# Cross-attention block: the first two chunks of queries are opened together

## What was changed

FIRST and SECOND leave the loop over phases and get an order of their own on every engine. SECOND's queries and stack lie in the two halves of `h`, which are not used so early. SECOND's scores for the maxima are made half at a time among FIRST's core, and SECOND's core runs beside FIRST's tail. The transfers that build the stacks are issued from the queues of SyncE, ScalarE and GpSimd, and the row maxima go out in 8 transfers, one for each pair of heads, in place of one; this holds in all chunks. The cast of the weights Wo, W1 and W2 moves from ScalarE to GpSimd; the low parts of the keys and of FIRST's queries move from VectorE to GpSimd, and SECOND's normalisation from VectorE to ScalarE. The dummy transposes within FIRST's core are gone, and 8 stand before its first pair. In the core of the diff, the order for VectorE (`save_o` to `residual_lo`) and for TensorE (`keep_busy` to `turn_residual`) are whole:

```diff
-            for p in (0, 1):
-                phase((0, p), p)
...
+            def stack_maxima(c):
+                sp.wait_ge(S["mt_ready"], upto(c, 1, 1))
+                for g in range(NP):
+                    sp.dma_start(f32(query_rows(c)[3:P:HALF, g, :]), f32(neg_max_t[g:H:NP, :])
+                                 ).then_inc(max_row_loaded[g], 16)
...
-                sp.wait_ge(S["mt_ready"], upto(front, 1, 1))
-                sp.dma_start(f32(q_stack[3:P:8, :, :]), f32(neg_max_t[:]).unsqueeze(1).broadcast_to([H, NP, C])
-                             ).then_inc(S["q_stack_loaded"], 16)
-
-            part2(None, FIRST, None, True)
+                stack_maxima(front)
+
+            sp.wait_ge(S["pick_spread"], 1)
+            sp.wait_ge(S["kd_hi_ready"], KT)
+            stack_keys(sp, 0, 0, "k_rows_loaded")
+            stack_keys(sp, 1, 0, "k_rows_loaded")
+            sp.wait_ge(S["q_zeroed"], 1)
+            sp.wait_ge(S["q_hi_ready"], upto(FIRST, KT, KT))
+            stack_queries(sp, FIRST, 0, 0, "q_stack_loaded")
+            sp.wait_ge(S["q_first_lo_ready"], KT)
+            stack_queries(sp, FIRST, 1, 1, "q_stack_loaded")
+            stack_maxima(FIRST)
+
+            sp.wait_ge(S["q_stack_loaded"], queries_loaded(FIRST))
+            sp.wait_ge(S["h_zeroed"], 1)
+            sp.wait_ge(S["q_hi_ready"], upto(SECOND, KT, KT))
+            stack_queries(sp, SECOND, 0, 0, "q_stack_loaded")
+            sp.wait_ge(S["q_lo_ready"], lows(SECOND, KT))
+            stack_queries(sp, SECOND, 1, 1, "q_stack_loaded")
+            stack_maxima(SECOND)
+            sp.wait_ge(S["x2_ready"], upto(FIRST, 2, 2))
+            sp.dma_start(xs[0][:], x_d[2]).then_inc(x_loaded[0], 16)
+            part2(SECOND, (1, 0), FIRST, True)
+
...
-                pool.tensor_tensor(dst, raw, hi, ALU.subtract).then_inc(S[done], 1)
+            def split_weight(w, raw, name):
+                pool.wait_ge(S[name + "_loaded"], 16)
+                pool.tensor_copy(w[0][:], raw).then_inc(S[name + "_hi_ready"], 1)
+                pool.wait_ge(S[name + "_hi_ready"], 1)
+                pool.tensor_tensor(w[1][:], raw, f32(w[0][:]), ALU.subtract).then_inc(S[name + "_lo_ready"], 1)
...
+            for t in range(KT):
+                pool.wait_ge(S["q_full_ready"], t + 1)
+                pool.tensor_tensor(qt[1][:, t, :], f32(qt[1][:, t, :]), f32(qt[0][:, t, :]),
+                                   ALU.subtract).then_inc(S["q_first_lo_ready"], 1)
+            split_weight(wo, wo_raw, "wo")
+            pool.wait_ge(S["k_rows_loaded"], 2 * QPT * 16)
+            pool.wait_ge(S["k_rest_loaded"], QPT * 16)
             choose_keys(0)
             pool.wait_ge(S["rows_loaded"], 32)
             add_bo(FIRST)
-            lo(w1[1][:], w1_raw, f32(w1[0][:]), "w1_hi_ready", "w1_lo_ready")
-            lo(w2[1][:], w2_raw, f32(w2[0][:]), "w2_hi_ready", "w2_lo_ready")
+            pool.wait_ge(S["h_zeroed"], 1)
+            pool.wait_ge(S["q_hi_ready"], upto(SECOND, KT, KT))
+            stack_queries(pool, SECOND, 2, 0, "q_rest_loaded")
+            split_weight(w1, w1_raw, "w1")
             add_bo(SECOND)
+            split_weight(w2, w2_raw, "w2")
+
...
+            act.wait_ge(S["mean_rstd_ready"], 1)
+            normalise((0, 1))
+            query_hi(FIRST, AB_BANKS, 1)
+            for t in range(KT):
+                act.activation(f32(qt[1][:, t, :]), AB_BANKS[t], ACT.Identity, bias=q_bias[:, t:t + 1]
+                               ).then_inc(S["q_full_ready"], 1)
+            normalise((2, 3))
+            keep_values(0)
+            turned_hi(SECOND, CD_BANKS)
+            act.wait_ge(S["q_zeroed"], 1)
+            act.wait_ge(S["q_hi_ready"], upto(FIRST, KT, KT))
+            stack_queries(act, FIRST, 2, 0, "q_stack_loaded")
+            keep_values(2)
+            act.wait_ge(S["v_set"], 1)
+            act.wait_ge(S["v_ready"], 2)
+            place_values(0)
+            query_hi(SECOND, CD_BANKS, 0)
...
+            exponentials(FIRST, range(1))
+            query_hi(SECOND, CD_BANKS, 1)
+            exponentials(FIRST, range(1, NP))
+            for j in (2, 3):
+                act.wait_ge(S["pv_ps"], upto(FIRST, QT, j + 1))
+                act.activation(o_raw[:, j, :], BANK[AB[j % 2]], ACT.Copy).then_inc(S["o_first_ready"], 1)
+
+            exponentials(SECOND, range(0, 2))
+            outputs_hi(FIRST)
+            exponentials(SECOND, range(2, NP))
+            residual_hi(FIRST)
...
+            save_o(FIRST, 0)
+            for n in range(6):
+                half_max(n)
+            save_o(FIRST, 1)
+            for n in range(6, 16):
+                half_max(n)
+            dve.wait_ge(S["mt_ps"], upto(SECOND, 1, 1))
+            dve.tensor_copy(neg_max_t[:], BANK["C"][0:H, :]).then_inc(S["mt_ready"], 1)
+
+            for q in range(QT):
+                divide(FIRST, q)
+            outputs_lo(FIRST)
+            save_o(SECOND, 0)
+            residual(FIRST)
+            save_o(SECOND, 1)
+            save_o(SECOND, 2)
+            residual_lo(FIRST)
+
+            save_o(SECOND, 3)
+            divide(SECOND, 0)
+            divide(SECOND, 1)
+            stats_of((1, 0))
+            mean_var((1, 0))
+            divide(SECOND, 2)
+            divide(SECOND, 3)
+            split_h(FIRST, 0)
+            outputs_lo(SECOND)
+            normalise((1, 0))
+            split_h(FIRST, 1)
+            residual(SECOND)
+            for k in range(KT):
+                turned_lo((1, 0), TURNED, k)
+            for t in range(KT):
+                queries_lo((1, 0), PROJ, t)
+            find_max((1, 0), 0)
+            split_h(FIRST, 2)
+            for q in range(1, QT):
+                find_max((1, 0), q)
+            turned_max((1, 0))
+            residual_lo(SECOND)
...
+            def half_score(n):
+
+                s, a = n // 2, n % 2
+                if s == 0:
+                    pe.wait_ge(S["q_lo_ready"], lows(SECOND, a + 1))
+                elif a == 0:
+                    pe.wait_ge(S["half_max_ready"], s)
+                else:
+                    pe.wait_ge(S["max_ready"], QT * KT + s)
+                score(SECOND, CD_BANKS[a][:, 0:HPT // 2 * NK], s % QT, s // QT, a
+                      ).then_inc(S["half_ps"] if a == 0 else S["s_ps"], 1)
...
+            keep_busy(PAIR[0][:, 0, :], 8)
+            pair_scores(FIRST, 0)
+            pair_scores(FIRST, 1)
+            for n in range(3):
+                project_part(SECOND, CD_BANKS, 1, n)
+            pair_scores(FIRST, 2)
+            pair_scores(FIRST, 3)
+            values(FIRST, 0)
+            for n in range(4):
+                half_score(n)
+            pair_scores(FIRST, 4)
+            pair_scores(FIRST, 5)
+            half_score(4)
+            half_score(5)
+            values(FIRST, 1)
+            for n in range(6, 10):
+                half_score(n)
+            pair_scores(FIRST, 6)
+            pair_scores(FIRST, 7)
+            values(FIRST, 2)
+            half_score(10)
+            half_score(11)
+            values(FIRST, 3)
+            for n in range(12, 16):
+                half_score(n)
+            turn_max(SECOND, BANK["C"])
+
+            for q in range(QT):
+                turn_o(FIRST, q)
+            pair_scores(SECOND, 0)
+            pair_scores(SECOND, 1)
+            turn_outputs(FIRST)
+            pair_scores(SECOND, 2)
+            pair_scores(SECOND, 3)
+            values(SECOND, 0)
+            project_o(FIRST, 0)
+            pair_scores(SECOND, 4)
+            pair_scores(SECOND, 5)
+            values(SECOND, 1)
+            project_o(FIRST, 1)
+            pair_scores(SECOND, 6)
+            pair_scores(SECOND, 7)
+            turn_residual(FIRST)
+            values(SECOND, 2)
+
+            up_tile(FIRST, 0)
+            values(SECOND, 3)
+            up_tile(FIRST, 1)
+            turn_o(SECOND, 0)
+            turn_o(SECOND, 1)
+            up_tile(FIRST, 2)
+            turn_o(SECOND, 2)
+            turn_o(SECOND, 3)
+            turn_outputs(SECOND)
+            up_tile(FIRST, 3)
+            project_o(SECOND, 0)
+            project_o(SECOND, 1)
+            for k in range(KT):
+                turn_x((1, 0), TURNED, k)
+            up_tile(FIRST, 4)
+            project_q((1, 0), PROJ)
+            scores((1, 0), 0, True)
+            up_tile(FIRST, 5)
+            scores((1, 0), 1, True)
+            up_tile(FIRST, 6)
+            scores((1, 0), 2, True)
...
-                    pe.wait_ge(S["v_ready"], B)
-                    keep_busy(BANK["B"], 10)
```

More of the change, by code:

```diff
@@ L243, in part2 @@
                     return
[L244 to L256, removed]
-                                     ).then_inc(S["q_stack_loaded"], 16)
+                sp.wait_ge(S["st_ps"], upto(tail, NP, NP))
@@ L258, in part2 @@
+                sp.wait_ge(S["q_hi_ready"], upto(front, KT, KT))
+                stack_queries(sp, front, 0, 0, "q_stack_loaded")
```

(187 more changed lines are left out.)

406 lines of the change are left out of this document (228 added, 178 removed).

## The computation

```python
q = layernorm(q_x, ln_q_g, ln_q_b) @ Wq.T
kv = layernorm(kv_x, ln_kv_g, ln_kv_b) @ Wkv.T
...
attn = jnp.einsum('bhqd,bhkd->bhqk', q, k) * scale
attn = jax.nn.softmax(attn, axis=-1)
out = jnp.einsum('bhqk,bhkd->bhqd', attn, v)
out = out.transpose(0, 2, 1, 3).reshape(B, Nq, D)
x = q_x + out @ Wo.T + bo
h = jax.nn.silu(x @ W1.T + b1)
x = x + h @ W2.T + b2
```

## The kernel as it stood

| what | value |
|---|---|
| median of three runs | 385.47 us |
| time of the profiled execution | 385.33 us |
| span of the profiled execution | 383.6 us |
| TensorE (PE) busy, share of the span | 366.9 us (96%) |
| VectorE (DVE) busy | 258.2 us (67%) |
| ScalarE (ACT) busy | 171.7 us (45%) |
| GpSimd (POOL) busy | 80.9 us (21%) |
| mean granted TensorE clock, share of full speed | 0.996 |

### One profiled run, no edit

The page is one execution under the profiler, slowest core; times in us unless marked ns, Lnnn a source line. Parts: engine busy times, 40 slices in busy tenths (PEclk is TensorE's granted clock), DMA queues, the critical chain, the costliest instruction groups (busy, mean ns, idle before and its releaser), DMA issues.

```text
span 383.6 us, 6252 instructions
## 1 busy us (share of the span) xinstructions
PE 366.9 (96%) x2422; PEld 287.4 (75%) x2422; DVE 258.2 (67%) x443; ACT 171.7 (45%) x224; POOL 80.9 (21%) x71
## 2 busy tenths in 40 slices
PE   7988976899999999999999999999999999999996
PEld 6754564388868986788768885788758985789896
DVE  4982583688847886588857885688847891764351
ACT  3566313843555345644545255544455255431220
POOL 7579003500330024200320025101220020002000
PEclk9999998999999999999999999999999999999999
DMA  7772423035201630143201720143111520100101
GB/s 265 273 205 48 101 64 82 3 82 138 27 2 56 168 82 2 56 100 119 27 12 48 211 30 0 55 119 107 22 54 24 144 27 2 55 2 0 56 0 56
DMA packets 19365, 28.06 MB, mean 73 GB/s; under 512 B 2395, under 2 KB 11407, under 8 KB 19087
## 3 DMA queue, kind: packets, MB, share of 16 engines
q1 hardware_dynamic: 18048, 25.75, 25.4%
q10 hardware_dynamic: 1039, 1.37, 1.0%
q0 software_dynamic: 256, 0.63, 0.6%
HBM read 7.93 MB, written 4.19 MB: 32 GB/s over the span
## 4 chain that ended last, share of the span: by engine, by line
PE 82%; DVE 7%; ACT 4%; DMA 3%; SPq 2%; issue 1%; POOL 0%; ACTq 0%; POOLq 0%
PE ps L840 23%; PE ps L804 23%; PE ps L818 8%; PE ps L693 8%; PE ps L954 6%; PE ps L719 5%; PE ps L864 5%; PE ps L733 3%; DMA q_stack<-neg_max_t 2%; SPq L256 2%; ACT probs L455 2%; DVE xt_lo L659 1%; DMA o_raw<-in_ctx 1%; DVE neg_max L541 1%; DVE x2t_lo L685 1%
## 5 line engine op out<-in xcount | busy, mean ns | idle before, releaser
L455 ACT ACTIVATE probs<-ps 77x1024 f32<-77x1024 f32 x64 | 61.6, 1018 | 53.1 <-PE ps L864 53.0
L473 ACT ACTIVATE h_full<-ps,par 128x512 f32<-128x512 f32 x64 | 44.0, 689 | 83.7 <-PE ps L804 83.7
L840 PE MATMUL ps<-w_hi,h_hi 128*128 128x256 f32 x256 | 75.2, 294 | 0.1
L840 PE MATMUL ps<-w_hi,h_lo 128*128 128x256 f32 x256 | 72.1, 282 | 0.0
L840 PE MATMUL ps<-w_lo,h_hi 128*128 128x256 f32 x256 | 72.0, 281 | 0.0
L372 POOL TENSOR_TENSOR x<-x,b_row 128x1024 f32<-128x1024 f32 x8 | 20.4, 2553 | 210.8 <-PE ps L693 210.8
L840 PEld LDWEIGHTS ps<-w_hi,h_hi 128*128 128x128 f32 x256 | 48.2, 188 | 17.8 <-issue 17.5
L541 DVE TENSOR_REDUCE neg_max<-ps 128x8 fp32r<-128x616 f32 x64 | 48.0, 793 | 8.2 <-PE ps L733 8.1
L596 DVE TENSOR_TENSOR h_lo<-h_full,h_hi 128x1024 fp32r<-128x1024 f32 x32 | 51.7, 1615 | 1.1
L840 PEld LDWEIGHTS ps<-w_lo,h_hi 128*128 128x128 f32 x256 | 48.2, 188 | 0.0
L840 PEld LDWEIGHTS ps<-w_hi,h_lo 128*128 128x128 f32 x256 | 48.2, 188 | 0.0
(11 more groups left out here) (91 smaller groups left out, 532.9 us busy)
## 6 DMA issues: line engine op xcount, KB each, us to landing
q_stack<-qt_hi SPq DMA_DIRECT2D x64, 128.0 KB, 2.6
x<-in_x SPq DMA_DIRECT2D x8, 512.0 KB, 3.9
q_stack<-qt_lo SPq DMA_DIRECT2D x32, 128.0 KB, 2.6
out<-x SPq DMA_DIRECT2D x7, 512.0 KB, 2.8
q_stack<-neg_max_t SPq DMA_DIRECT2D x8, 256.0 KB, 4.3
h_full<-in_w1T SPq DMA_DIRECT2D x1, 1024.0 KB, 7.4
h_full<-in_w2T SPq DMA_DIRECT2D x1, 1024.0 KB, 9.3
probs<-in_wkvT ACTq DMA_DIRECT2D x1, 512.0 KB, 5.8
```

The lines of the kernel that those rows point to most:

```text
L455: act.activation(probs[0:NK, g % PTR, :, :], PAIR[g % 2][0:NK], ACT.Exp, scale=SCALE).then_inc(S["exp_ready"], 1)
L473: act.activation(h_full[:, f, :], BANK[CD[f % 2]], ACT.Silu, bias=par[:, B1 + f:B1 + f + 1]).then_inc(S["h_full_ready"], 1)
L840: last = pe.matmul(BANK[CD[s]][:, q * D:(q + 1) * D], h[a][:, f, (2 * s + q) * P:(2 * s + q + 1) * P], w2[w][:, f, :], start=(f == 0 and q ...
```

## Forecast, written ahead of the run

The prediction took the opening before 96.02 us as a chain of latencies, the only place to win. Its terms, 8 + 4 + 2 - 4 = 10 us, start the steady work near 86: 375.5 us forecast, within 369 to 382.

## Timing with the edit

The kernel now needs 3.8% more time.

The changed kernel takes 400.2 us (median of four runs, 400.1 to 401.56) against 385.09 us of the kernel before beside it: a ratio of 1.0385, with a 95% interval of 1.0323 to 1.0446. It is slower by 15 us, where 10 us less had been forecast. Medians here are over all runs of a kernel, ratios over its fast runs alone, since some executions fall into a slower state at a lower clock. The profiled execution took 400.1 us, its span is 398.3 us (before 383.6 us).

The account below looks back on a forecast made before the run.

Parts of the forecast that it names:

- 4 us given back: Stretch from 74 to 96 us, VectorE already busy 17.83 of 22: more tail divisions and splits in strict order cost 4 us.
- 8 us of the second core hidden beside the first tail, and 4 us of maxima out of it: SECOND's core, 64 to 74 us: about 8 us hidden; its reductions, 6.3 us, move to FIRST's core, winning about 4.
- The row that the forecast read as ScalarE's bound: SECOND's core almost alone from 64 to 74 us, taken as bounded by ScalarE's exponentials, 8.10 us busy of 10.
- First pair 2 us earlier: Start of FIRST's core, at 32.68 us before: shared queues bring the first pair about 2 us earlier.
- the transfer of 4.33 us: Maxima transfer: the eight replacing it have the first down products to hide behind, as the one of 4.33 us had.
- The steady part stays: From the down products at 96.02 us to the end: products, order and loop stay, so 287.6 us stay too.
- The rival for the other side: Opening grows some 5 us, to 390: half maxima hold FIRST's divisions, GpSimd's casts the first SiLU; slower by over 1%: 0.05.

## Review

### Why the prediction was wrong

**The main cause.** The change slowed the opening in two places, and both were repaired singly and together. First, the dummy transposes (work for TensorE whose results nothing reads) within the core of the first chunk (FIRST) were removed; TensorE idled around the first pairs and fell from 2.4 to 1.2 GHz for 20 us, from 38 to 58 us, while the scores of the second chunk (SECOND) had been added to that very stretch. Second, the third chunk's front was queued behind the second chunk's divisions and outputs, so that it ran as a chain on VectorE after 78 us, with TensorE busy for 22.96 of 31.4 us. With dummies put back alone the kernel took 395.98 us, with the front ahead of the tail again alone 392.2 us, with both 385.83 us, against 400.2 us for the change and 385.09 us before it. The move that was to win 12 us won next to nothing. In the forecast's terms, from the traces: 1.7 us for the move in place of 8 + 4, 0.5 for the earlier pair in place of 2, 10.0 given back in the last stretch in place of 4, and 5.8 us for the clock and 1.1 us for the steady part, which the sum had at nothing: 14.7 us lost in place of 10 won.

- *The clock was not in the sum at all.* The forecast took every duration at full clock and did not ask what held it. The kernel before shows a granted clock of 1.00 in FIRST's core (5.70 us busy of 6 between 38 and 44), with 26 dummies in it, and the diff removed these. The kernel before without them fell to 0.50 between 40 and 48 us and took 388.35 us, against 384.94 with them beside it. In the changed kernel the missing dummies cost 4.2 us by the medians (400.2 and 395.98), and 6.4 us once the later order was mended (392.2 and 385.83); in the traces the stretch around FIRST's core alone shows 5.8 and 6.0 us. The Trainium skill, in "TensorE: Matmul & The Clock Gate", section "What's actually happening", says that the throttled clock is the default and that activity releases it; the trace agrees, with the fall behind a stretch in which TensorE was busy for 4.45 of 6 us, and no fall where dummies made that 5.88.
- *"4 us given back" in the last stretch was the step that was sized wrong.* The forecast saw that VectorE was busy for 17.83 of 22 us there and would get more, but charged only a part of the work. It did not see that the diff puts the third chunk's front (chunk (1, 0)) behind the second chunk's divisions, outputs and residual, where it becomes a chain: statistics, normalisation, turn, split, projection, split, then four rounds of scores and maxima. VectorE's busy time in the stretch rose to 24.59 us. Measured: 10.0 us. Put back in the old order, the stretch went from 31.28 to 21.90 us, and the kernel from 400.2 to 392.2 us.
- *"8 us of the second core hidden beside the first tail, and 4 us of maxima out of it" was right in what left and wrong in what stayed.* The core left its old place: that stretch fell by 9.5 us. But in its new place it was not free. At full clock, from FIRST's first pair to its first up product, the kernel needed 34.6 us in place of 26.8, so 7.8 us came back, the maxima included; 5.0 us of it had come by FIRST's first division, which stands behind SECOND's half maxima in VectorE's queue. And some 1.7 of the 9.5 us is not the core: the profiled execution of the kernel before had a dip of the clock there (0.79 from 56 to 64; 3.4 us at half speed, half of it lost, as an estimate). So the move as such won nothing. The row that the forecast read as ScalarE's bound (8.10 us busy of 10) shows TensorE busy for 8.46 of the same 10, waits in its pipeline counted, so the core had less room to hide than it took. By the chain of the kernel with both repairs, which no run took apart further, the first tail is a series of short steps on three engines whose queues run in order; steps of the second core that stand ahead of its steps add to it.
- *"First pair 2 us earlier":* 0.5 us, 32.16 in place of 32.68. In the new kernel, too, the pair waited for the transfer of the maxima. The forecast took the transfer of 4.33 us as hidden behind down products; the chain from which it was read has it as the last step ahead of FIRST's first pair, not hidden.
- *The steady part stays:* nearly right; from the first down product to the end it grew by 1.1 to 1.2 us, in every kernel that had the change. It is spread over the phases, and its cause stays open.
- *The rival for the other side* (strict orders run one after another, 390 us) named one mechanism that came (the first division starts behind the half maxima, 5.0 us later counted from the first pair) and priced the whole at 5 us where the two orders cost some 18 us; its second half, GpSimd's casts holding the first SiLU, did not come: GpSimd's work on the weights ended at 53.2 us, and the first SiLU ran at 76.93, behind its products. A chance of 0.05 was far too small for a change that fixes the order by hand on five engines.

### What to carry to other kernels

Dummy instructions and idle gaps are part of the schedule: before a change removes dummies or puts more products behind a wait, look at the granted clock of that stretch and at what TensorE does just ahead of it. When a stage is moved beside another one, count what is queued ahead of each step of the other's chain on every engine, and not only whether the engines' busy time has room: here 9.5 us left one place and 7.8 us came back in the other. And follow the stage that is pushed out, too; the third chunk's front, of which the change says nothing, cost 10 us.

### What the runs showed of the hardware

Short dips of TensorE's clock come and go from one execution of a kernel to the next, and they carry much of the spread of the times. Executions of the kernel before with a mean granted clock of 1.0 had spans of 381.5 to 382.6 us, those with 0.996 had 383.1 to 383.6 us, and those with 0.978 or 0.982 had 386.0 to 387.2 us; of these no trace shows where the clock fell. With dummies back and the order mended, a clock of 0.999 or 1.0 went with 383.2 to 383.4 us and one of 0.991 with 385.8 or 385.9 us. So at full clock the twice repaired kernel is still 0.6 to 1.9 us slower than the kernel before, and a profile of one execution can show a dip that belongs to the execution and not to the change; the fall from 38 to 58 us does belong to it, as both profiles without the dummies in the changed kernel show it (0.50 and 0.52), and both with them don't.

One subtraction on VectorE in the last stretch took 3.28 us where most of the same form took 1.22 or 1.23 us. The timelines of VectorE and GpSimd in the kernel after, one line of each:

```profile
87.96 3.28 DVE L745 TENSOR_TENSOR h_lo<-h_full,h_hi 128x1024 fp32r<-128x1024 f32 x1
```

```profile
87.40 2.75 POOL L363 TENSOR_TENSOR x<-x,bo_row 128x1024 f32<-128x1024 f32 x1 [3.79 <-DVE xn L651]
```

GpSimd's addition ran from 87.40 to 90.15, and the subtraction ended at 91.24, 1.09 us behind it: it seems to have done nothing until the addition was over. The Trainium skill, in "SBUF — State Buffer", section "SBUF: two separate sides", says that VectorE with two operands in SBUF and GpSimd share a pair of ports that one of them holds for the whole instruction while the other blocks. The trace agrees with that: 2 us of the long last stretch. In the kernel with both repairs the subtractions there took 1.23 us, and GpSimd's addition ran earlier (71.47 to 73.84). This is no single case: six of the 32 such subtractions are long in the kernel before too, as at 139.11 (3.30 us) beside an addition from 138.71 to 141.32, and it again ended 1.09 us behind the addition. The change brought one of the six into the last stretch of the opening, where the kernel before has the first of them at 96.49, behind the first down product.
